# Sorting the edges of a graph network: places by column blocks and predicated copies instead of whole-row running sums

## The chip, the cores and the metric

The kernel runs on one core of one Trainium2 chip. The metric is the device time of one execution in microseconds. Three executions of the kernel before took 19527.36, 19530.09 and 19543.64 us, so the median is 19530.09 us.

## What is computed

A graph with 12500 nodes of 96 features and 212500 directed edges (100000 random pairs in both directions, and a loop at every node) goes through four graph layers: three attention layers in a chain, one query/key/value layer, two rounds of a gather-and-sum layer, and a mean layer. Each ends in a sum over the edges of a destination node. The core of one of them, and the edge list that all of them share:

```python
src = jnp.concatenate([_s, _d, _loop])
dst = jnp.concatenate([_d, _s, _loop])
_o = jnp.argsort(dst, stable=True)
src = src[_o]
dst = dst[_o]
...
e = jax.nn.leaky_relu(alpha_s[src] + alpha_d[dst], NEG_SLOPE)
ex = jnp.exp(e - m[dst])
alpha = ex / (den[dst] + 1e-16)
msg = h[src] * alpha[:, :, None]
out = jax.ops.segment_sum(msg, dst, num_segments=N)
```

The edges arrive sorted by `dst`. One layer (the query/key/value one) sums by `src`, so the kernel needs a second order of the same edges, sorted by the node tile of `src` (98 tiles of 128 nodes). Making that order on the chip is the stage that the change touches.

## The kernel before, in words

The program has two parts. `plan_edge_tiles` works out on the chip how the edges are laid out (the first 3.6 ms or so of the trace), and the layers then gather, multiply and sum with that plan. The plan is a chain of phases with a barrier of all engines between them (`phase`, whose exit waits for every engine): the edges are loaded and counted by tile (`load_ends`), then `sort_by_source` sorts them, then `lay_out` makes the tables.

`sort_by_source` holds the edges as 128 rows of `E_COLS` = 1664 columns. It has three phases.

1. The places. TensorE makes `base`, for each row and tile the place ahead of the row's first edge of the tile. Then a loop over pairs of tiles (49 iterations of two) runs on VectorE: `mask` is 1 where an edge's tile is j (L352), `running` is the running sum of the mask from `base` (L358, a scan), `masked` is their product (L365). GpSimd adds `masked` to `place` (L330). A row's edge belongs to one tile, so after 98 tiles `place` holds each edge's place in the sorted order. `mask`, `running` and `masked` have two buffers each, and semaphores (`masks_ready`, `running_ready`, `masked_ready`, `added`) order them.
2. The scatter, and the plan of the runs. VectorE first interleaves the edge's two ends into `pairs` (L379, L380). ScalarE then stages 13 columns of places and pairs at a time as integers into one of two buffers (`stage`, L563 and L564; it waits for `scattered[r]`, the landing of the 13 transfers that used the buffer before), and GpSimd issues 13 indirect transfers for each stage (L591), one for each column: 128 pairs of 8 bytes each to their places in `edge_pairs` in DRAM. There are 64 steps of two stages, 1664 transfers in all. Ahead of them GpSimd makes a few constants (L577 to L585). Beside the scatter VectorE counts the edges by the destination's tile (`count_below`), matches tiles (L390) for a product on TensorE (L504), and works out runs (L477, L490) with TensorE (L540). VectorE's last work in the phase is L495.
3. The sorted list is read back (L602), split (L614) and stored (L606, L607).

The phase of the scatter ends when the last transfer has landed and VectorE, TensorE and SyncE are done too.

What sets the order around the change is the program text of each engine, and the semaphores: every engine runs its own list in order.

Of the kernel before, what the change touches and what calls it, by code (L numbers as in the profile page):

```python
# [27 lines left out]
NT = -(-N // P)  # L28
# [20 lines left out]
E_ROWS = P  # L49
SORT_COLS = 13  # L50
SORT_STEPS = -(-E // (2 * SORT_COLS * P))
E_COLS = SORT_STEPS * 2 * SORT_COLS
E_SLOTS = E_ROWS * E_COLS
LAST_COLS = E - (E_ROWS - 1) * E_COLS
LAST_NODE = NT * P - 1
NO_NODE = NT * P
# [235 lines left out]
def sort_by_source(nc, g, b):  # L292
# [5 lines left out]
    with ExitStack() as ctx:  # L298
        def sb(name, shape, dt=F32):
            return ctx.enter_context(nc.sbuf_tensor(name, shape, dt))  # L300
# [1 line left out]
        earlier = sb("earlier", [E_ROWS, E_ROWS])  # L302
        in_tile = sb("in_tile", [E_ROWS, NT])
        base = sb("base", [E_ROWS, NT])
        mask = sb("mask", [E_ROWS, 2, E_COLS], BF16)
        running = sb("running", [E_ROWS, 2, E_COLS])
        masked = sb("masked", [E_ROWS, 2, E_COLS])
        place = sb("place", [E_ROWS, E_COLS])
        pairs = sb("pairs", [E_ROWS, E_COLS, 2], I32)
        place_stage = sb("place_stage", [E_ROWS, 2, SORT_COLS], I32)  # L310
        pair_stage = sb("pair_stage", [E_ROWS, 2, SORT_COLS, 2], I32)

        with phase(nc, "earlier_ready", "in_tile_ready", "base_summed", "base_steps",
                   "masks_ready", "running_ready", "masked_ready", "added") as (
                block, earlier_ready, in_tile_ready, base_summed, base_steps,
                masks_ready, running_ready, masked_ready, added):
            @block.gpsimd
            def _(pool):
                done = Chain(pool, earlier_ready)
                done(nc.gpsimd.memset(earlier[:], 1.0))  # L320
                done(nc.gpsimd.affine_select(out=earlier[:], in_=earlier[:], compare_op=ALU.is_gt,
                                             fill=0.0, base=0, pattern=[[1, E_ROWS]],
                                             channel_multiplier=-1))
                nc.gpsimd.memset(place[:], -1.0).then_inc(added, 2)
                with pool.Fori(0, NT // 2) as i:
                    for r in range(2):
                        j = i * 2 + r
                        pool.wait_ge(masked_ready, j + 1)
                        pool.wait_ge(added, j + 2)
                        nc.gpsimd.tensor_tensor(place[:], place[:], masked[:, r, :], ALU.add)\  # L330
                            .then_inc(added, 1)

            @block.tensor
            def _(pe):
                pe.wait_ge(earlier_ready, 2)
                pe.wait_ge(in_tile_ready, 1)
                nc.tensor.matmul(b.ps_count[0:E_ROWS, 0:NT], g.ones[0:E_ROWS, 0:E_ROWS],
                                 b.source_count[:, 0:NT], start=True, stop=False)
                nc.tensor.matmul(b.ps_count[0:E_ROWS, 0:NT], earlier[:], in_tile[:],
                                 start=False, stop=True).then_inc(base_summed, 1)  # L340

            @block.vector
            def _(dve):
                done = Chain(dve, base_steps)
                nc.vector.tensor_tensor(in_tile[:], b.source_count[:, 1:NT + 1],
                                        b.source_count[:, 0:NT], ALU.subtract).then_inc(in_tile_ready, 1)
                dve.wait_ge(base_summed, 1)
                done(nc.vector.tensor_copy(base[:], b.ps_count[0:E_ROWS, 0:NT]))
                with dve.Fori(0, NT // 2) as i:

                    for r in range(2):
                        nc.vector.tensor_scalar(  # L352
                            out=mask[:, r, :], in0=b.own_tile[:],
                            scalar1=g.iota[0:E_ROWS, bass.ds(i * 2 + r, 1)],
                            scalar2=None, op0=ALU.is_equal).then_inc(masks_ready, 1)
                    for r in range(2):
                        dve.wait_ge(masks_ready, i * 2 + r + 1)
                        nc.vector.tensor_tensor_scan(  # L358
                            out=running[:, r, :], data0=mask[:, r, :], data1=mask[:, r, :],
                            initial=base[:, bass.ds(i * 2 + r, 1)], op0=ALU.add, op1=ALU.max)\  # L360
                            .then_inc(running_ready, 1)
                    for r in range(2):
                        dve.wait_ge(running_ready, i * 2 + r + 1)
                        dve.wait_ge(added, i * 2 + r + 1)
                        nc.vector.tensor_tensor(masked[:, r, :], running[:, r, :], mask[:, r, :],  # L365
                                                ALU.mult).then_inc(masked_ready, 1)
                    dve.wait_ge(masked_ready, i * 2 + 2)

        scattered = g.scattered
        plan = run_plan_buffers(nc, ctx)  # L370
        with phase(nc, "pairs_ready", "staged", "scatter_begun", "count_steps", "iota_placed", "run_constants",
                   "tiles_matched", "tiles_counted", "run_steps", "run_given", "run_product", "runs_reached",
                   "run_starts", "run_starts_used", "runs_stored") as (
                block, pairs_ready, staged, scatter_begun, count_steps, iota_placed, run_constants,
                tiles_matched, tiles_counted, run_steps, run_given, run_product, runs_reached,
                run_starts, run_starts_used, runs_stored):
            @block.vector
            def _(dve):
                nc.vector.tensor_copy(pairs[:, :, 0], b.far_i[:]).then_inc(pairs_ready, 1)  # L379
                nc.vector.tensor_copy(pairs[:, :, 1], b.own_i[:]).then_inc(pairs_ready, 1)  # L380

                count_below(nc, b, Chain(dve, count_steps), b.far_i, b.far_tile, b.destination_count)

# [175 lines left out]
            @block.scalar  # L559
            def _(act):  # L560
                def stage(i, r):
                    cols = bass.ds((i * 2 + r) * SORT_COLS, SORT_COLS)
                    nc.scalar.activation(place_stage[:, r, :], place[:, cols], ACT.Copy).then_inc(staged, 1)  # L563
                    nc.scalar.activation(pair_stage[:, r], pairs[:, cols, :], ACT.Copy).then_inc(staged, 1)  # L564

                act.wait_ge(pairs_ready, 2)
                for r in range(2):
                    stage(0, r)
                with act.Fori(1, SORT_STEPS) as i:
                    for r in range(2):  # L570
# [1663 lines left out]
```

## Time and profile before

| | us |
|---|---|
| median of three executions | 19530.09 |
| the profiled execution | 19523.07 |
| its span | 19521.4 |
| VectorE busy | 10961.4 (56%) |
| GpSimd busy | 10712.0 (55%) |
| TensorE busy | 8572.7 (44%) |
| ScalarE busy | 1796.7 (9%) |

The profile shows one execution. Its own time is 1.7 us more than its span, and 7 us less than the median. Busy shares are averages over a long program with stages of different limits, so the stage that is changed has to be read by its own stretch of time: the loop of the places runs from about 240 to 1160 us, the scatter from about 1167 to 3267 us. "idle before" is the time that an engine stood still just ahead of the instructions of a group, with what ended it; "issue" means that it waited for nothing that the profile shows. DMA_INDIRECT rows on POOL are the time in which GpSimd makes one indirect transfer's descriptors.

### The profile page before, as it was taken

The page shows a single profiled execution, that of the slowest core. Times are in us where ns is not written, and L with a number is a line of the kernel's source. Part 1 is how long each engine was busy: PE and PEld are TensorE (multiplying, and loading weights), DVE is VectorE, ACT ScalarE, POOL GpSimd, SP SyncE. Part 2 cuts the span into 40 slices and gives each one's busy share as a digit, 9 for nine tenths or more (in the row PEclk, how much of TensorE's full clock was granted, in tenths as well). Part 3 has the DMA queues.
Part 4 walks back from the last instruction along what each step waited for, and adds up shares of the span by engine and source line. Part 5 has one row for each costly group of instructions (what it writes and reads, how often), then busy time and mean ns, then how long its engine had stood idle before and what let it go on. Part 6 is the DMA issues. An engine that isn't in the chain of part 4 may idle for free. (4 is left out here: it accounts for less than half of the span.)

```text
span 19521.4 us, 242492 instructions
## 1 busy us (share of the span) xinstructions
PE 8572.7 (44%) x55493; PEld 7168.9 (37%) x55494; DVE 10961.4 (56%) x21349; ACT 1796.7 (9%) x4271; POOL 10712.0 (55%) x10611
## 2 busy tenths in 40 slices
PE   0016100244444444453454456555345644563455
PEld 0005100244443344443444445555224522451245
DVE  8996000355555555554555566666545654665466
ACT  0000000000000000000000011111231033113300
POOL 2467775377773777747777547777104600550065
PEclk9999999555555555555555566666556755775576
DMA  0000000334443343433443433333578857875787
GB/s 7 0 1 2 1 1 12 82 104 104 104 103 68 104 104 104 104 68 103 104 105 104 80 94 99 99 99 99 136 216 243 225 149 216 250 188 158 216 252 187
DMA packets 1641217, 2192.86 MB, mean 112 GB/s; under 512 B 402376, under 2 KB 1130626, under 8 KB 1640584
## 3 DMA queue, kind: packets, MB, share of 16 engines
q0 software_dynamic: 446720, 1015.63, 22.1%
q1 hardware_dynamic: 970140, 765.62, 11.9%
q10 hardware_dynamic: 223920, 407.73, 7.7%
q14 instruction: 401, 3.28, 0.1%
q8 instruction: 36, 0.59, 0.0%
HBM read 1442.46 MB, written 475.96 MB: 98 GB/s over the span
## 5 line engine op out<-in xcount | busy, mean ns | idle before, releaser
L1372 POOL DMA_INDIRECT arena<-gat_table,idx_stage x5280 | 5219.3, 989 | 2383.1 <-issue 1659.4
L2058 POOL DMA_INDIRECT arena<-edge_rows,idx_stage x1728 | 1633.9, 946 | 4003.7 <-ACT idx_stage L2046 3523.2
L1300 PE MATMUL ps_sum<-arena 128*128 128x100 f32 x14080 | 3080.7, 408 | 499.6 <-DVE arena L1680 414.6
L1300 PEld LDWEIGHTS ps_sum<-arena 128*128 128x128 f32 x14080 | 2918.5, 316 | 568.3 <-issue 568.3
L1295 DVE TENSOR_TENSOR acc<-acc,ps_sum 128x100 f32 x7040 | 1808.5, 257 | 1449.6 <-issue 458.9
L1256 POOL DMA_INDIRECT arena<-kv_table,idx_stage x1760 | 1756.9, 998 | 764.4 <-issue 562.9
L1978 PE MATMUL ps_rows<-arena 128*128 x5280 | 1385.3, 444 | 1758.3 <-issue 1413.5
L1487 PE MATMUL ps_dst<-arena 128*128 x5280 | 757.3, 189 | 2626.5 <-DVE arena L1286 2397.8
L591 POOL DMA_INDIRECT edge_pairs<-pair_stage,place_stage x1664 | 1593.4, 958 | 508.2 <-issue 508.2
L2078 PE MATMUL ps_sum<-arena 128*128 128x96 bf16 (+1 forms) x20736 | 1335.1, 242 | 972.7 <-DVE acc L2111 913.9
L2078 PEld LDWEIGHTS ps_sum<-arena 128*128 128x128 bf16 x20736 | 1263.5, 120 | 1045.4 <-DVE acc L2111 984.8
L1487 PEld LDWEIGHTS ps_dst<-arena 128*128 128x128 bf16 x5280 | 549.1, 104 | 2944.2 <-issue 2792.5
L1978 PEld LDWEIGHTS ps_rows<-arena 128*128 128x128 bf16 x5280 | 706.1, 134 | 2436.4 <-issue 2105.3
L1286 DVE TENSOR_SCALAR arena<-dloc_rows,part_no 128x1024 bf16<-128x1024 bf16 (+1 forms) x1544 | 819.8, 531 | 1002.1 <-DMA dloc_rows<-dloc_row_dram 1001.2
L1790 PE MATMUL ps_query<-arena 128*128 x3536 | 822.0, 427 | 979.7 <-DVE arena L1286 979.7
L1942 DVE CAST acc<-ps_rows 128x1152 bf16<-128x1152 f32 x660 | 896.1, 1358 | 597.2 <-PE ps_rows L1978 597.2
L1790 PEld LDWEIGHTS ps_query<-arena 128*128 128x128 f32 x3536 | 769.8, 330 | 1016.6 <-issue 1016.6
L1535 DVE TENSOR_TENSOR arena<-arena 128x32 f32<-128x32 f32 x660 | 132.1, 200 | 1795.9 <-DMA arena<-arena 1718.6
L2100 DVE TENSOR_TENSOR arena<-ps_iota,arena 128x2048 bf16<-128x2048 f32 x432 | 989.8, 2291 | 14.9
L1947 ACT ACTIVATE acc<-ps_rows 128x1152 bf16<-128x1152 f32 x660 | 746.2, 1131 | 1313.6 <-PE ps_rows L1978 1313.6
L1272 DVE TENSOR_TENSOR arena<-ps_iota,dloc 128x1024 f32<-128x1024 f32 x660 | 801.4, 1214 | 1.0
L504 PE MATMUL run_ps_edges<-run_far_match,run_own_match 128*98 128x98 bf16 x1664 | 187.7, 288 | 1292.2 <-DVE run_far_match L390 1292.2
(287 smaller groups left out, 9936.6 us busy)
## 6 DMA issues: line engine op xcount, KB each, us to landing
edge_rows<-acc SPq DMA_DIRECT2D x660, 640.0 KB, 3.5
dloc_rows<-dloc_row_dram ACTq DMA_DIRECT2D x1555, 256.0 KB
arena<-arena SPq DMA_DIRECT2D x660, 400.0 KB
arena<-gat_table,idx_stage POOLq DMA_INDIRECT x5280
arena<-kv_table,idx_stage POOLq DMA_INDIRECT x1760
arena<-edge_rows,idx_stage POOLq DMA_INDIRECT x1728
edge_pairs<-pair_stage,place_stage POOLq DMA_INDIRECT x1664, 2.1
gat_table<-arena SPq DMA_DIRECT2D x42, 350.0 KB
```

The costliest lines, as they stand in the source:

```text
L591: nc.gpsimd.indirect_dma_start(out=g.edge_pairs[:, :], out_offset=bass.IndirectOffsetOnAxis(ap=place_stage[:, r, k:k + 1], axis=0), in_=pa ...
L1256: nc.gpsimd.indirect_dma_start(out=ring[:, r, k, 0:width], out_offset=None, in_=table[:, :], in_offset=bass.IndirectOffsetOnAxis(ap=g.idx_ ...
L1295: done(nc.vector.tensor_tensor(sums, sums, part, ALU.add))
L1300: last = nc.tensor.matmul(ps_sum[:, k // 4, (k % 4) * P:(k % 4) * P + width], onehot[:, r, k, :], rows[:, r, k, 0:width], start=True, stop ...
L1372: nc.gpsimd.indirect_dma_start(out=g.gat_ring[:, r, k, :], out_offset=None, in_=g.gat_table[:, :], in_offset=bass.IndirectOffsetOnAxis(ap= ...
L1487: last = nc.tensor.matmul(ps_dst[:, k:k + 1], g.gat_onehot_t[:, r, k, :], g.alpha_parts[:, bass.ds(node_tiles[k], 1)], start=True, stop=True)
L1790: last = nc.tensor.matmul(ps_query[:, r, k // 4:k // 4 + 1, (k % 4) * D:(k % 4 + 1) * D], g.onehot_t[:, k, :], g.query[:, bass.ds(node_til ...
L1942: return engine_copy(rows[:, r, tiles, 0:DEG], ps_rows[:, tiles, 0:DEG])
L1978: last = nc.tensor.matmul(ps_rows[:, k:k + 1, 0:DEG], g.node_onehot_t[:, r, k, :], g.parts[:, bass.ds(node_tiles[k], 1), :], start=True, s ...
L2058: nc.gpsimd.indirect_dma_start(out=bf16_ring[:, r, k].rearrange("p s w -> p (s w)"), out_offset=None, in_=g.edge_rows[:, :], in_offset=bas ...
L2078: last = nc.tensor.matmul(ps_sum[:, k, 0:end - first], g.run_onehot[:, r % 2, k * RUN + s, :], bf16_ring[:, r, k, s, first:end], start=s = ...
L2100: nc.vector.tensor_tensor(g.run_onehot[:, r % 2], ps_iota.unsqueeze(1).to_broadcast([P, SUPER * RUN, P]), g.run_local[:, r % 2].rearrange( ...
```

## The change

The places are made in `BLOCKS` = 4 blocks of 416 columns, and moved from the first phase into the second, where the scatter is. For each block VectorE loops over all 98 tiles: a mask of 416 columns, a scan whose second operand is a buffer of zeros (`nothing`) and whose output lies in PSUM (`running`, the two banks of `ps_t`), a copy of the scan's last column back into `base` (so that the next block goes on from there), and a predicated copy of the running sum into `place` where the mask is set. GpSimd's additions and the products on VectorE are gone. `base` now has the 1 taken off that the memset of `place` to -1 took off before. The two interleaving copies (`pairs`) move ahead into the first phase. ScalarE's stages wait for `blocks_sorted`: block n's stages (16 steps of two) may begin when block n's places are there. The number of indirect transfers and their order stay the same. `count_below` and what follows on VectorE come behind the fourth block.

```diff
+BLOCKS = 4
+BLOCK_STEPS = SORT_STEPS // BLOCKS
+BLOCK_COLS = E_COLS // BLOCKS
...
-        mask = sb("mask", [E_ROWS, 2, E_COLS], BF16)
-        running = sb("running", [E_ROWS, 2, E_COLS])
-        masked = sb("masked", [E_ROWS, 2, E_COLS])
+        mask = sb("mask", [E_ROWS, 2, BLOCK_COLS], BF16)
...
-                nc.gpsimd.memset(place[:], -1.0).then_inc(added, 2)
-                with pool.Fori(0, NT // 2) as i:
-                    for r in range(2):
-                        j = i * 2 + r
-                        pool.wait_ge(masked_ready, j + 1)
-                        pool.wait_ge(added, j + 2)
-                        nc.gpsimd.tensor_tensor(place[:], place[:], masked[:, r, :], ALU.add)\
-                            .then_inc(added, 1)
+                done(nc.gpsimd.memset(place[:], 0.0))
...
+                done(nc.vector.tensor_copy(pairs[:, :, 0], b.far_i[:]))
+                done(nc.vector.tensor_copy(pairs[:, :, 1], b.own_i[:]))
                 dve.wait_ge(base_summed, 1)
-                done(nc.vector.tensor_copy(base[:], b.ps_count[0:E_ROWS, 0:NT]))
...
+                done(nc.vector.tensor_scalar(out=base[:], in0=b.ps_count[0:E_ROWS, 0:NT], scalar1=-1.0,
+                                             scalar2=None, op0=ALU.add))
...
+        running = b.ps_t[0:E_ROWS, :, 0:BLOCK_COLS]
+        nothing = plan.ps_col[0:E_ROWS, 0:BLOCK_COLS]
...
-                nc.vector.tensor_copy(pairs[:, :, 0], b.far_i[:]).then_inc(pairs_ready, 1)
-                nc.vector.tensor_copy(pairs[:, :, 1], b.own_i[:]).then_inc(pairs_ready, 1)
+                Chain(dve, zero_steps)(nc.vector.memset(nothing, 0.0))
+
+                def sort_block(n):
+
+                    cols = slice(n * BLOCK_COLS, (n + 1) * BLOCK_COLS)
+                    begun = n * NT
+                    with dve.Fori(0, NT // 2) as i:
+                        for r in range(2):
+                            nc.vector.tensor_scalar(
+                                out=mask[:, r, :], in0=b.own_tile[:, cols],
+                                scalar1=g.iota[0:E_ROWS, bass.ds(i * 2 + r, 1)],
+                                scalar2=None, op0=ALU.is_equal).then_inc(masks_ready, 1)
+                        for r in range(2):
+                            dve.wait_ge(masks_ready, i * 2 + (begun + r + 1))
+                            nc.vector.tensor_tensor_scan(
+                                out=running[:, r, :], data0=mask[:, r, :], data1=nothing,
+                                initial=base[:, bass.ds(i * 2 + r, 1)], op0=ALU.add, op1=ALU.add)\
+                                .then_inc(running_ready, 1)
+                        for r in range(2):
+                            dve.wait_ge(running_ready, i * 2 + (begun + r + 1))
+                            dve.wait_ge(placed, i * 2 + (begun + r + 1))
+                            dve.sem_inc(copy_begun, 1)
+                            nc.vector.tensor_copy(base[:, bass.ds(i * 2 + r, 1)],
+                                                  running[:, r, BLOCK_COLS - 1:BLOCK_COLS]).then_inc(carried, 1)
+                            nc.vector.copy_predicated(place[:, cols], mask[:, r, :].bitcast(U16), running[:, r, :])\
+                                .then_inc(placed, 1)
+                        dve.wait_ge(carried, i * 2 + (begun + 2))
+                        dve.wait_ge(placed, i * 2 + (begun + 3))
+                    dve.sem_inc(blocks_sorted, 1)
+
+                dve.sem_inc(placed, 1)
+                for n in range(BLOCKS):
+                    sort_block(n)
...
-                act.wait_ge(pairs_ready, 2)
-                for r in range(2):
-                    stage(0, r)
-                with act.Fori(1, SORT_STEPS) as i:
-                    for r in range(2):
-                        act.wait_ge(scattered[r], i * (16 * SORT_COLS))
-                        stage(i, r)
+                for n in range(BLOCKS):
+                    act.wait_ge(blocks_sorted, n + 1)
+                    if n == 0:
+                        for r in range(2):
+                            stage(0, r)
+                    with act.Fori(max(1, n * BLOCK_STEPS), (n + 1) * BLOCK_STEPS) as i:
+                        for r in range(2):
+                            act.wait_ge(scattered[r], i * (16 * SORT_COLS))
+                            stage(i, r)
```

Two places show how the order moves. The first is VectorE's list from the barrier ahead of the places to the start of `count_below`. Before, the loop of the places (one iteration is for two tiles; of its two masks and two scans one stands here) lies ahead of the barrier (L103, L377):

```order
L348 COPY base<-ps_count 128x98
...
L352 TENSOR_SCALAR mask<-edge_own_tile,iota 128x1664
...
L358 SCALAR_TENSOR_TENSOR running<-mask,base 128x1664
...
L365 TENSOR_TENSOR masked<-running,mask 128x1664 x2
...
L103 UNCONDITIONAL_BRANCH
L377 UNCONDITIONAL_BRANCH
L379 COPY pairs<-far_i 128x1664
L380 COPY pairs<-own_i 128x1664
L256 TENSOR_SCALAR edge_node_tile_i<-far_i 128x1664
```

Now the list goes as follows; the loop's body (each of its instructions twice, once for each tile of the pair) stands there four times, once for each block, and `L260` (`count_below`) comes behind the fourth:

```order
L340 COPY pairs<-far_i 128x1664
L341 COPY pairs<-own_i 128x1664
L343 TENSOR_SCALAR base<-ps_count 128x98
L107 UNCONDITIONAL_BRANCH
...
L360 MEMSET run_ps_col 128x416
...
L368 TENSOR_SCALAR mask<-edge_own_tile,iota 128x416
...
L374 SCALAR_TENSOR_TENSOR ps_t<-mask,base,run_ps_col 128x416
...
L382 COPY base<-ps_t 128x1
L384 COPY_PREDICATED place<-mask,ps_t 128x416
```

The barrier (L107) now lies ahead of the loop, and the interleaving copies ahead of the barrier.

The second place is GpSimd's list around the same barrier. Before, the additions stood in a loop ahead of the barrier:

```order
L324 MEMSET place 128x1664
...
L330 TENSOR_TENSOR place<-place,masked 128x1664
...
L103 UNCONDITIONAL_BRANCH
...
L577 MEMSET run_zeros 98x98
```

Now there is nothing between the memset and the barrier:

```order
L324 MEMSET place 128x1664
L107 UNCONDITIONAL_BRANCH
...
L591 MEMSET run_zeros 98x98
L592 MEMSET run_beyond 98x1
...
L605 DMA edge_pairs<-pair_stage,place_stage 212992x2
```

So GpSimd has only its constants ahead of the first transfer, which waits for ScalarE's first stage, and through it for the first block.

## Rows read from the trace of the kernel before

**Rows 1.** Page: span, and busy time of the engines.
```profile
span 19521.4 us, 242492 instructions
PE 8572.7 (44%) x55493; PEld 7168.9 (37%) x55494; DVE 10961.4 (56%) x21349; ACT 1796.7 (9%) x4271; POOL 10712.0 (55%) x10611
```

**Rows 2.** Stretches: us, busy of PE, PEld, DVE, ACT, POOL, PEclk, DMA share, GB/s.
```profile
240.00:1160.00 920.00, 0.10 (x1) 0.00 (x0) 891.35 (x295) 0.00 (x0) 446.15 (x99) 1.00 0.00 0
1166.00:2056.00 890.00, 447.29 (x2834) 406.71 (x2834) 656.91 (x790) 18.22 (x108) 674.47 (x705) 1.00 0.02 1
2056.00:3268.00 1212.00, 0.00 (x0) 0.00 (x0) 0.00 (x1) 24.28 (x144) 918.90 (x960) 1.00 0.02 1
```

**Rows 3.** Groups by line, 0 to 4500 us: xcount | busy us, mean ns | idle before.
```profile
L591 POOL DMA_INDIRECT edge_pairs<-pair_stage,place_stage x1664 | 1593.4, 958 | 508.2 <-issue 508.2
L330 POOL TENSOR_TENSOR place<-place,masked 128x1664 f32<-128x1664 f32 x98 | 445.7, 4548 | 473.4 <-DVE masked L365 469.5
L352 DVE TENSOR_SCALAR mask<-edge_own_tile,iota 128x1664 bf16<-128x1664 bf16 x98 | 364.1, 3755 | 20.8 <-DVE masked L365 20.5 <-DVE base L348 0.3
L358 DVE TENSOR_TENSOR_SCAN running<-mask,base 128x1664 f32<-128x1664 bf16 x98 | 355.1, 3663 | 0.0
```

**Rows 4.** Order of time around the loop's start: start us, us, engine, line.
```profile
238.34 0.26 DVE L345 TENSOR_TENSOR in_tile<-source_count 128x98 f32<-128x98 f32 x1 [0.95 <-PEq L105]
...
240.67 1.22 DVE L352 TENSOR_SCALAR mask<-edge_own_tile,iota 128x1664 bf16<-128x1664 bf16 x2 [0.27 <-DVE base L348]
241.80 7.25 DVE L358 TENSOR_TENSOR_SCAN running<-mask,base 128x1664 f32<-128x1664 bf16 x2
```

**Rows 5.** Order of time from the loop's end to the scatter's start.
```profile
1150.59 8.95 POOL L330 TENSOR_TENSOR place<-place,masked 128x1664 f32<-128x1664 f32 x2 [9.56 <-DVE masked L365]
...
1160.33 1.03 DVE L379 COPY pairs<-far_i 128x1664 int32<-128x1664 int32 x1 [8.09 <-PEq L105]
...
1162.33 0.21 ACT L563 ACTIVATE place_stage<-place 128x13 int32<-128x13 f32 x1 [0.75 <-DVE pairs L380]
...
1166.87 1.16 POOL L591 DMA_INDIRECT edge_pairs<-pair_stage,place_stage  x1 [1.09 <-issue]
```

**Rows 6.** Order of time where VectorE's work in the scatter's phase ends.
```profile
2055.55 0.45 DVE L495 TENSOR_SCALAR run_run_row_i<-run_run_row 128x576 int32<-128x576 f32 x1
2055.81 1.02 POOL L591 DMA_INDIRECT edge_pairs<-pair_stage,place_stage  x1 [0.30 <-issue]
...
2057.14 0.96 POOL L591 DMA_INDIRECT edge_pairs<-pair_stage,place_stage  x1 [0.31 <-issue]
```

**Rows 7.** The scatter's last transfer in the order of time.
```profile
3266.35 0.96 POOL L591 DMA_INDIRECT edge_pairs<-pair_stage,place_stage  x1 [0.30 <-issue]
```

**Rows 8.** L352 alone: duration in ns, least, median and most.
```profile
L352 DVE TENSOR_SCALAR mask<-edge_own_tile,iota x98: 648/3572/4073, 240.7 to 1137.4; 128x1664 bf16<-128x1664 bf16 x98
```

**Rows 9.** Other VectorE groups of the trace by shape, for durations.
```profile
L1566 DVE TENSOR_TENSOR_SCAN arena<-arena 80x128 f32<-80x128 bf16 x528 | 218.3, 442 | 11.7
L470 DVE COPY run_super_base<-ps_t 128x576 f32<-128x576 f32 x1 | 0.8, 758 | 2.4 <-PE ps_t L529 2.4
L734 DVE TENSOR_SCALAR far_key<-ps_t 128x128 f32<-128x128 f32 x14 | 3.9, 281 | 0.0
L1201 DVE COPY alpha_dst<-ps_out 128x4 f32 x294 | 47.5, 162 | 76.5 <-PE ps_out L1173 68.4
L1720 DVE RECIPROCAL recip<-recip 128x392 f32<-128x392 f32 x3 | 7.8, 2603 | 0.1
```

**Rows 10.** L1286, a mask beside gathers of the first layers: durations in ns.
```profile
L1286 DVE TENSOR_SCALAR arena<-dloc_rows,part_no x1544: 473/486/955, 3739.8 to 18631.8; 128x1024 bf16<-128x1024 bf16 x165, 128x1024 f32<-128x1024 bf16 x28
```

**Rows 11.** Order of time, gathers beside short VectorE instructions on SBUF.
```profile
3738.99 1.11 POOL L1372 DMA_INDIRECT arena<-gat_table,idx_stage  x1 [0.30 <-issue]
...
3739.82 0.52 DVE L1286 TENSOR_SCALAR arena<-dloc_rows,part_no 128x1024 bf16<-128x1024 bf16 x1
3740.40 0.94 POOL L1372 DMA_INDIRECT arena<-gat_table,idx_stage  x1 [0.30 <-issue]
```

More of the change, by code:

```diff
@@ L53 @@
 E_SLOTS = E_ROWS * E_COLS
+BLOCKS = 4
+BLOCK_STEPS = SORT_STEPS // BLOCKS
+BLOCK_COLS = E_COLS // BLOCKS
+assert BLOCK_STEPS * BLOCKS == SORT_STEPS and BLOCK_COLS <= 512
 LAST_COLS = E - (E_ROWS - 1) * E_COLS
@@ L311, in sort_by_source @@
         pair_stage = sb("pair_stage", [E_ROWS, 2, SORT_COLS, 2], I32)
[L313 to L316, printed above, removed]
+        with phase(nc, "earlier_ready", "in_tile_ready", "base_summed", "base_steps") as (
+                block, earlier_ready, in_tile_ready, base_summed, base_steps):
             @block.gpsimd
@@ L346, in _ @@
                                         b.source_count[:, 0:NT], ALU.subtract).then_inc(in_tile_ready, 1)
+                done(nc.vector.tensor_copy(pairs[:, :, 0], b.far_i[:]))
+                done(nc.vector.tensor_copy(pairs[:, :, 1], b.own_i[:]))
                 dve.wait_ge(base_summed, 1)
-                done(nc.vector.tensor_copy(base[:], b.ps_count[0:E_ROWS, 0:NT]))
-                with dve.Fori(0, NT // 2) as i:
-                    for r in range(2):
[L352 to L355, printed above, removed]
-                    for r in range(2):
[L357 to L367, printed above, removed]
@@ L369, in sort_by_source @@
+                done(nc.vector.tensor_scalar(out=base[:], in0=b.ps_count[0:E_ROWS, 0:NT], scalar1=-1.0,
+                                             scalar2=None, op0=ALU.add))
         scattered = g.scattered
         plan = run_plan_buffers(nc, ctx)
-        with phase(nc, "pairs_ready", "staged", "scatter_begun", "count_steps", "iota_placed", "run_constants",
+        running = b.ps_t[0:E_ROWS, :, 0:BLOCK_COLS]
+        nothing = plan.ps_col[0:E_ROWS, 0:BLOCK_COLS]
+        with phase(nc, "zero_steps", "masks_ready", "running_ready", "carried", "copy_begun", "placed", "blocks_sorted",
+                   "staged", "scatter_begun", "count_steps", "iota_placed", "run_constants",
@@ L372, in sort_by_source @@
                    "tiles_matched", "tiles_counted", "run_steps", "run_given", "run_product", "runs_reached",
                    "run_starts", "run_starts_used", "runs_stored") as (
-                block, pairs_ready, staged, scatter_begun, count_steps, iota_placed, run_constants,
+                block, zero_steps, masks_ready, running_ready, carried, copy_begun, placed, blocks_sorted,
+                staged, scatter_begun, count_steps, iota_placed, run_constants,
                 tiles_matched, tiles_counted, run_steps, run_given, run_product, runs_reached,
@@ L564, in stage @@
                     nc.scalar.activation(pair_stage[:, r], pairs[:, cols, :], ACT.Copy).then_inc(staged, 1)
-                act.wait_ge(pairs_ready, 2)
-                for r in range(2):
-                    stage(0, r)
-                with act.Fori(1, SORT_STEPS) as i:
-                    for r in range(2):
-                        act.wait_ge(scattered[r], i * (16 * SORT_COLS))
-                        stage(i, r)
+                for n in range(BLOCKS):
[7 more added lines that the diff above has]
+                            stage(i, r)
             @block.gpsimd
```

## The prediction

> **What bounds the kernel now.** I read four views in turn. The page's shares come first [rows 1]: VectorE 56%, GpSimd 55%, nothing near full, so the shares say nothing about one stage. The stretches come next [rows 2]. From 240 to 1160 us VectorE is busy 891 of 920 us and GpSimd 446; no transfer moves. From 1166 to 2056 us GpSimd, VectorE and TensorE all work. From 2056 to 3268 us VectorE and TensorE do nothing, and GpSimd keeps the pace it had (919 us busy in 1212, 76%, as 674 in 890). So the second phase is set by GpSimd, and its VectorE work ends 1.2 ms too early to matter.
>
> The groups say what each engine does [rows 3]: 1664 transfers of 958 ns with 508 us of issue time between them. From the first transfer's start at 1166.87 [rows 5] to the last one's at 3266.35 [rows 7] are 2099.5 us in 1663 steps, 1.262 us each. That pace is the same with VectorE busy or idle. The loop of the places is bound by VectorE, and partly by a conflict: the mask takes 3755 ns on average [rows 3] but 648 at least [rows 8]. The two first masks, with no addition running on GpSimd, take 1.22 us together [rows 4]; later ones begin while the addition of 4548 ns runs, and last until it lets go.
>
> Today the two stages stand in a row: places until 1159.5, then barrier and constants, then 1664 transfers. The path to the end of the phase is the places, then the scatter.
>
> **The change, part by part.**
>
> *The first transfer moves ahead.* It needs the first phase, the barrier, and block 0.
>
> Phase one: VectorE starts at 238.34 [rows 4]. The interleaving copies, 1.03 us [rows 5] each, stand beside TensorE's product and run until about 240.7; `base` takes some 0.3 more. The product was ready in time for a mask at 240.67 [rows 4], so the copies cost 0.5 us here, and the 2.1 us they took on VectorE at 1160.33 are gone. The barrier took 0.8 us (additions over at 1159.54, copy at 1160.33 [rows 5]), so the second phase begins near 241.8. The memset of the zeros and the loop's start add 1 us: the first mask at 242.8.
>
> Block 0 is 49 iterations of two tiles, with four kinds of instruction, twice each:
> - Mask, 416 columns: 648 ns at 1664 columns [rows 8] and 473 at 1024 [rows 10] give 0.273 ns a column, so 0.31 us.
> - Scan: 3663 ns at 1664 [rows 3], 442 at 128 [rows 9], 2.10 ns a column, so 1.05 us.
> - Carry, one column out of PSUM: 162 ns, as the copy of four columns [rows 9].
> - Predicated copy: no row shows one. Instructions with one source, out of PSUM, take 281 ns at 128 columns and 758 at 576 [rows 9], 1.065 ns a column, so 0.59 us. Upper bound: the scan's slope, 1.05 us.
>
> Twice the sum is 4.22 us. One iteration's end costs 0.43 us as now (20.5 us of idle time in 48 [rows 3]), so 4.65. Neighbours overlap by 0.08 us (two scans in 7.25 us [rows 4]), which would take off up to 0.6; against that, the second carry waits for the first predicated copy, and more register instructions stand between short ones. I let these cancel and keep 4.65 us, with bounds of 4.0 and 5.8 (predicated copies at the scan's slope, 0.9 more, and 0.25 of gaps). 49 of them: 228 us (196 to 284).
>
> So block 0 is done at 471. ScalarE's first stage and the first issue take 0.5 us more (0.21 us an activation [rows 5]). GpSimd's constants, which now hold the first transfer until 1166.87 although ScalarE staged at 1162.33 [rows 5], lie under block 0; so does ScalarE's table load. First transfer: about 471.4 instead of 1166.87. **Gain: 695 us** (639 to 728).
>
> *GpSimd's 98 additions* (446 us [rows 3]) go, but they were beside VectorE's work; their worth is that the masks no longer wait for them, which is in the sum above.
>
> *Blocks 1 to 3* take 228 us each on VectorE, a block's scatter 32 x 13 x 1.262 = 525 us. VectorE is always ahead: block 1 is there at 699, wanted at 996. Cost nothing. If the pair of tiles took over 10.7 us (525/49) this cover would be gone.
>
> *VectorE's other work* is put back behind the fourth block. It took from 1160.33 to 2056.00 [rows 5, 6], 896 us, less 2 for the moved copies. Now: 242.8 + 4 x 228 + 894 = 2049 us. The scatter ends at 471.4 + 2100 = 2571. TensorE's waits for that work move along with it. Cost nothing, with 520 us to spare; SyncE's store of the runs comes behind L495, also before the scatter's end.
>
> *The pace of the scatter* beside masks. The masks use VectorE on SBUF alone, as L495 does: the transfer beside L495 (0.45 us) took 1.02 us in place of 0.96, and the next began 1.33 us later in place of 1.26 [rows 6]. Beside L1286 and the small casts ahead of it a gather took 1.11 instead of 0.94 [rows 11]. So a short instruction of this kind costs the running transfer 0.01 to 0.17 us. 294 masks in blocks 1 to 3, the shortest of these, at 0.04: **12 us lost** (3 to 50). All other new instructions read or write PSUM, like the 208 pairs of L390 beside the scatter now, which left the pace alone.
>
> Here a rule of the Trainium skill speaks against the change. "SBUF — State Buffer", the box on the trap in which VectorE blocks a DMA: while VectorE runs in a mode that uses both ports, GpSimd can't write descriptors at all. By that rule each mask stops GpSimd for its whole length, and the sum would be that of the second case below. Rows 6 and 11 show a part of the length (0.07 of 0.45 us), not the whole.
>
> *Behind the phase* nothing is changed; it all moves ahead.
>
> Sum against the profiled execution (19523.07, 1.7 above its span): 19523.07 - 695.5 + 12 = 18839.6, so **18840 us**. The median is 7 us above that execution, within the scatter of runs.
>
> **The rivals.**
>
> *Masks stop the scatter.* Each of the 294 masks holds GpSimd for its full 0.31 us: 91 us lost in place of 12, so 18919. For it: the mask and GpSimd's additions do exclude each other now (3755 against 648 ns). Against it: the rows above, with a sixth to a third of an instruction's length.
>
> *Masks wait for the scatter.* As a mask waits for an addition now (3.1 us more), it might wait for a transfer's descriptors. Two waits of 3.1 us make a pair 10.9 us long in blocks 1 to 3, 534 us a block. VectorE would then end the phase, at 471 + 3 x 534 + 894 = 2967, so 300 us of the gain are left: 19223. Against it: L1286 runs among gathers with a median of 486 ns and a least of 473 [rows 10].
>
> *The new loop is slow, and VectorE ends the phase (the other side).* The places and VectorE's old work now stand in one list in the scatter's phase. Its end passes 3267 when 242.8 + 4B + 894 does, at B = 532 us a block or 10.9 us a pair. With the predicated copy as the unknown, that needs 3.7 us each, 8.9 ns a column; the slowest row per column is the reciprocal, 2603 ns for 392, 6.6 ns [rows 9], which would make a pair 9.0 us and still leave a gain. At 12.2 us a pair (600 us a block) the phase would end at 3537, 270 us late: 19793.
>
> *The scatter doesn't begin early.* If the stages were held until the fourth block, the first transfer would come at 1155: 11 us gained, 19512, no change that can be told. Against it: ScalarE's first wait is for one block, and GpSimd's list has nothing of the loop ahead of its first transfer.
>
> **How the numbers follow.** Forecast 0.82; masks stop the scatter 0.11; masks wait 0.02; no early start 0.02; slow loop 0.03. The range takes the forecast's bounds: pairs of 4.0 us and 3 us lost give 18798, pairs of 5.8 us and 50 us lost give 18934; the latter also holds the second case. I widen the lower end to 18790 for a barrier or a start that costs less. Some 0.2% of the time (39 us) is what a measurement of this kernel can tell from no change. Faster by more than that: 0.82 + 0.11 + 0.02 = 0.95; within: 0.02; slower: 0.03.
>
> **What would show it.** Right: the first row of L605 near 470 us and the last near 2580; a pace of 1.26 to 1.27 us throughout; masks near 0.3 us, scans near 1.05, predicated copies near 0.6; VectorE's last work near 2050 and idle until the list is read back. Transfers of 1.1 us or more in the stretch from 470 to 1155 alone would show the second case, masks of over 1 us the third, a last VectorE row behind the last transfer the slow loop. Wrong altogether: a start of the scatter behind 700 us, or stages behind the scatter that changed their length.

## The result, and the profile after

The changed kernel took 18812.22 us (median of four executions, 18811.33 to 18817.13), the kernel before 19534.01 in the same measurement. The ratio is 0.9631, 95% interval 0.9614 to 0.9647. The forecast was 18840 us, so it lay 28 us too high, inside its range.

The profiled execution has a span of 18810.1 us, 711.3 less than before [rows 1]. The page of the changed kernel, the busy times of the engines:

```profile
span 18810.1 us, 245102 instructions
...
PE 8585.6 (46%) x55493; PEld 7174.5 (38%) x55494; DVE 10825.3 (58%) x22624; ACT 1796.8 (10%) x4271; POOL 10268.7 (55%) x10513
```

GpSimd's busy time fell by 443 us, about its 98 additions; that is not where the time went. The stretches of the changed kernel show where it went: block 0, blocks 1 to 3 beside the scatter, VectorE's other work, the rest of the scatter (columns as in [rows 2]):

```profile
240.00:458.00 218.00, 0.98 (x4) 0.73 (x4) 187.97 (x398) 1.83 (x5) 4.37 (x7) 1.00 0.00 0
458.00:1107.00 649.00, 0.00 (x0) 0.00 (x0) 567.16 (x1173) 13.16 (x78) 492.69 (x513) 1.00 0.02 1
1107.00:1943.00 836.00, 398.38 (x2610) 358.38 (x2610) 641.52 (x767) 17.20 (x102) 635.00 (x661) 1.00 0.02 1
1943.00:2566.00 623.00, 48.87 (x224) 48.30 (x224) 19.17 (x30) 12.23 (x72) 472.88 (x492) 1.00 0.02 1
```

GpSimd is 76% busy in each of the last three, as it was in both halves of the scatter before. From 240 us on only 218 us pass before the first transfer, in place of 926.

The transfers by line: least, median and most duration in ns, first and last start. The single wait for ScalarE is the one for block 0; no later block was late:

```profile
L605 POOL DMA_INDIRECT edge_pairs<-pair_stage,place_stage x1664: 955/962/1879, 458.4 to 2564.4; - x185
its engine sat idle before it (us, times) until:
  issue: 506.5, 1663
  ACT pair_stage L576: 212.7, 1
```

Against [rows 5] and [rows 7] the first transfer starts 708.5 us earlier and the last 702.0. The groups of the new loop, by line and shape (count | busy us, mean ns | idle before):

```profile
L374 DVE TENSOR_TENSOR_SCAN ps_t<-mask,base,run_ps_col 128x416 f32<-128x416 bf16 x392 | 401.7, 1068 | 0.0
...
L384 DVE COPY_PREDICATED place<-mask,ps_t 128x416 f32<-128x416 uint16 x392 | 237.3, 605 | 0.0
...
L368 DVE TENSOR_SCALAR mask<-edge_own_tile,iota 128x416 bf16<-128x416 bf16 x392 | 123.8, 356 | 83.7 <-DVE place L384 83.3 <-DVE run_ps_col L360 0.4
...
L382 DVE COPY base<-ps_t 128x1 f32 x392 | 59.7, 152 | 26.0
```

One pair of tiles of block 0 in the order of time (start, duration, engine, line), and the masks of the next pair. From mask to mask are 4.34 us:

```profile
248.91 0.57 DVE L368 TENSOR_SCALAR mask<-edge_own_tile,iota 128x416 bf16<-128x416 bf16 x2 [0.44 <-DVE place L384]
249.39 2.06 DVE L374 TENSOR_TENSOR_SCAN ps_t<-mask,base,run_ps_col 128x416 f32<-128x416 bf16 x2
251.35 0.15 DVE L382 COPY base<-ps_t 128x1 f32 x1
251.40 0.61 DVE L384 COPY_PREDICATED place<-mask,ps_t 128x416 f32<-128x416 uint16 x1
252.14 0.16 DVE L382 COPY base<-ps_t 128x1 f32 x1
252.22 0.61 DVE L384 COPY_PREDICATED place<-mask,ps_t 128x416 f32<-128x416 uint16 x1
253.25 0.57 DVE L368 TENSOR_SCALAR mask<-edge_own_tile,iota 128x416 bf16<-128x416 bf16 x2 [0.43 <-DVE place L384]
```

Where block 3 ends and `count_below` begins, two transfers are stretched, beside L260 and L262 (1.03 us each, both on SBUF alone). Here the two engines are in each other's way:

```profile
1107.56 1.55 POOL L605 DMA_INDIRECT edge_pairs<-pair_stage,place_stage  x1 [0.31 <-issue]
1107.96 1.03 DVE L260 TENSOR_SCALAR edge_node_tile_i<-far_i 128x1664 int32<-128x1664 int32 x1 [0.30 <-DVE place L384]
1109.03 1.03 DVE L262 CAST edge_far_tile<-edge_node_tile_i 128x1664 bf16<-128x1664 int32 x1
...
1109.42 1.47 POOL L605 DMA_INDIRECT edge_pairs<-pair_stage,place_stage  x1 [0.30 <-issue]
...
1111.18 0.96 POOL L605 DMA_INDIRECT edge_pairs<-pair_stage,place_stage  x1 [0.30 <-issue]
```

### The profile page after: what moved, and what is told of

The parts are those of the page before. It is cut to its first block and busy times, and to the rows that moved or that the text cites. A ratio compares the mean times of both kernels' runs of the same rounds, so it can differ in the third digit from the quotient of the medians.

```text
span 18810.1 us, 245102 instructions
## 1 busy us (share of the span) xinstructions
PE 8585.6 (46%) x55493; PEld 7174.5 (38%) x55494; DVE 10825.3 (58%) x22624; ACT 1796.8 (10%) x4271; POOL 10268.7 (55%) x10513
## 5 line engine op out<-in xcount | busy, mean ns | idle before, releaser
L1286 DVE TENSOR_TENSOR arena<-ps_iota,dloc 128x1024 f32<-128x1024 f32 x660 | 801.3, 1214 | 1.2
```

## The experiments

All times are medians of four or five executions; each ratio is to the kernel before on the same chip and in the same measurement. These ran on chips that differ by 0.15% for one kernel, so ratios are compared where the runs are not of one measurement. "First" and "last" are the starts of the first and last transfer.

| run | us | ratio, 95% interval | first | last | last less first |
|---|---|---|---|---|---|
| the change | 18812.2 | 0.9631, 0.9614 to 0.9647 | 458.4 | 2564.4 | 2106.0 |
| hold_all | 19428.6 | 0.9949, 0.9933 to 0.9966 | 1096.3 | 3196.9 | 2100.6 |
| add_on_vector | 19390.0 | 0.9931, 0.9914 to 0.9947 | 1037.9 | 3137.3 | 2099.4 |
| masks_4x | 18869.2 | 0.9664, 0.9648 to 0.9680 | 528.4 | 2647.8 | 2119.4 |
| long_mask | 18896.1 | 0.9680, 0.9664 to 0.9696 | 513.8 | 2675.1 | 2161.3 |
| run_in_sbuf | 18900.8 | 0.9668, 0.9652 to 0.9684 | 458.8 | 2642.2 | 2183.4 |
| zeros_in_sbuf | 18900.0 | 0.9678, 0.9664 to 0.9693 | 458.9 | 2667.9 | 2209.0 |
| sums_in_sbuf | 18818.0 | 0.9637, 0.9623 to 0.9652 | 458.5 | 2583.8 | 2125.3 |
| after_again | 18789.0 | 0.9623, 0.9610 to 0.9636 | 458.4 | 2559.4 | 2101.0 |
| blocks_8 | 18759.4 | 0.9596, 0.9580 to 0.9612 | 389.5 | 2491.5 | 2102.0 |
| blocks_16 | 19191.6 | 0.9816, 0.9799 to 0.9832 | 354.9 | 2455.4 | 2100.5 |
| growing | 18737.0 | 0.9581, 0.9565 to 0.9597 | 355.7 | 2456.9 | 2101.2 |
| growing_again | 18713.3 | 0.9585, 0.9571 to 0.9598 | 355.3 | 2458.1 | 2102.8 |

### Is it the overlap or the cheaper places?

```diff
+                act.wait_ge(blocks_sorted, BLOCKS)
                 for n in range(BLOCKS):
-                    act.wait_ge(blocks_sorted, n + 1)
```

> The changed kernel with one edit: ScalarE's first stage waits for all four blocks, so places and scatter stand in a row again. My theory: overlap is the bulk of the gain, the cheaper places a small part. The first transfer comes at 244 + 4 x 212.5 + 1 = about 1095 us in place of 458, the time is 18812 + 637 = 19449 us, some 85 us better than before (a block still costs about 212 us). Rival, that the cheaper places carry the gain: less than 100 us above 18812.

The first transfer came at 1096.3 and the ratio was 0.9949. Of the 3.69% that the change gives, 0.51% are left when the stages wait for all blocks. The first transfer tells the same: 70.6 of 708.5 us come from cheaper places and what lies around them, 637.9 from the overlap. The rival falls.

### Do the masks and GpSimd's additions exclude each other?

In the kernel before, the additions go to VectorE's list:

```diff
-                        nc.gpsimd.tensor_tensor(place[:], place[:], masked[:, r, :], ALU.add)\
-                            .then_inc(added, 1)
...
+                        nc.vector.tensor_tensor(place[:], place[:], masked[:, r, :], ALU.add)\
+                            .then_inc(added, 1)
```

> The kernel before, with GpSimd's additions of masked to place moved to VectorE. Theory of the conflict (a mask waits while GpSimd's addition runs): masks fall from 3755 to about 650 ns, a pair of tiles from 18.8 to 16.1 us although VectorE has 98 more additions of 1.87 us, so about 130 us less than before, 19404 us. Rival (the mask is slow by itself, or the scan beside it): masks stay near 3700 ns and the added work comes on top, 22.3 us a pair, 19707 us.

The groups of that run:

```profile
L363 DVE TENSOR_TENSOR place<-place,masked 128x1664 f32<-128x1664 f32 x98 | 185.0, 1888 | 1.7
...
L345 DVE TENSOR_SCALAR mask<-edge_own_tile,iota 128x1664 bf16<-128x1664 bf16 x98 | 59.5, 650 | 20.7 <-DVE place L363 20.5 <-DVE base L341 0.3
```

The masks fell from 3755 ns [rows 3] to 650, and the kernel became 134 us shorter with 185 us more work on its busiest engine there. Moving the additions to GpSimd had cost more than it saved. It also shows that blocks of 416 columns with predicated copies are not the quickest way to all places: the first transfer, behind all of them, comes at 1037.9 here and at 1096.3 with blocks. What blocks buy is the early start. Blocks with the additions on VectorE, in place of predicated copies, were not tried.

### What does a mask cost the transfer beside it?

Three more masks of 416 columns for each tile, written to a buffer that nothing reads (masks_4x), and one more of 1664 columns (long_mask):

```diff
+                            for k in range(3):
+                                nc.vector.tensor_scalar(
+                                    out=more[:, r, k, :], in0=b.own_tile[:, cols],
...
+                            nc.vector.tensor_scalar(
+                                out=more[:, r, :], in0=b.own_tile[:],
...
```

> The changed kernel with three more masks of 416 columns for each tile in every block, written to a buffer that nothing reads. Both theories: block 0 takes 49 x 6 x 0.25 = 74 us more, so the first transfer comes near 532 us; VectorE's last work near 2290, still ahead of the scatter's end. Theory that masks of 0.3 us cost the scatter nothing that shows: mean transfer stays at 961 to 970 ns beside the blocks, time 18812 + 74 = 18886 us, at most 18900. Rival (each mask stops GpSimd for its whole length): 882 more masks beside the scatter at 0.33 us, 291 us on top, 19177 us.

> The changed kernel with one more mask for each tile in every block, of all 1664 columns (650 ns), written to a buffer that nothing reads. Block 0 takes 49 x 2 x 0.57 = 56 us more, so 18868 us without any effect on the scatter. Theory that such an instruction costs the scatter only what it outlasts some 0.4 us by (L260 of 1.03 us cost its transfer 0.6): about 0.2 us for each of 294, 18868 + 59 = 18927 us, transfers of 1.1 to 1.2 us beside them. Rival, whole length: 191 us on top, 19059 us. Rival, no cost at any length: 18868 us.

The first transfer moved by 70 and 55 us, as masks ahead of it must. Against the 2100.6 us of hold_all, where no mask lies beside a transfer, on the same chip, the scatter was 18.8 us longer beside 1176 masks of 0.33 us: 0.016 us each. Beside 294 long masks (and the 294 short ones) it was 60.7 us longer, 0.21 us for each long one, as worked out ahead: in the trace one transfer for each pair of tiles is stretched, by 0.41 us. In the order of time of long_mask the stretched transfer is the one at the pair of long masks:

```profile
703.54 0.96 POOL L610 DMA_INDIRECT edge_pairs<-pair_stage,place_stage  x1 [0.30 <-issue]
704.37 0.33 DVE L369 TENSOR_SCALAR mask<-edge_own_tile,iota 128x416 bf16<-128x416 bf16 x1 [0.43 <-DVE place L389]
704.61 0.65 DVE L373 TENSOR_SCALAR more<-edge_own_tile,iota 128x1664 bf16<-128x1664 bf16 x1
704.80 1.37 POOL L610 DMA_INDIRECT edge_pairs<-pair_stage,place_stage  x1 [0.30 <-issue]
705.17 0.32 DVE L369 TENSOR_SCALAR mask<-edge_own_tile,iota 128x416 bf16<-128x416 bf16 x1
705.41 0.65 DVE L373 TENSOR_SCALAR more<-edge_own_tile,iota 128x1664 bf16<-128x1664 bf16 x1
```

The two expected sums start from the change's 18812 us on another chip. By ratios, long_mask lies 0.49 to 0.57% of the time before above the change (0.9680 against 0.9631 and 0.9623), 96 to 111 us where 115 were expected, and masks_4x (0.9664) 64 to 80 us where 74 were expected. The term on which the theories differ is in the table's last column, and there "whole length" (191 us) and "nothing" both fall.

The change's own 294 masks: after_again has a scatter of 2101.0 us against 2099.5 before, with L260 and L262 in it for 1.1 us. So they cost nothing that can be seen. That is not because of their length alone, as the trace of masks_4x shows. Of the 681 transfers beside its blocks 181 last more than 1.0 us, 18.7 us more in all, which is the whole loss. In each of them a mask of 0.33 us that began 0.07 us or more ahead of the transfer had still about 0.23 us to run when it started, and the transfer took 0.10 us longer. The transfer at 706.57 is one of them (the first of the three masks from 706.49 runs until 706.81):

```profile
705.54 0.80 DVE L374 TENSOR_SCALAR more<-edge_own_tile,iota 128x416 bf16<-128x416 bf16 x3
706.25 0.32 DVE L369 TENSOR_SCALAR mask<-edge_own_tile,iota 128x416 bf16<-128x416 bf16 x1
706.49 0.80 DVE L374 TENSOR_SCALAR more<-edge_own_tile,iota 128x416 bf16<-128x416 bf16 x3
706.57 1.07 POOL L611 DMA_INDIRECT edge_pairs<-pair_stage,place_stage  x1 [0.30 <-issue]
```

In after_again no mask does that. Those that meet a transfer's start begin less than 0.04 us ahead of it, and those that begin near its middle wait themselves: 73 of 292 masks beside the scatter take 0.40 to 0.50 us.

```profile
704.71 0.56 DVE L368 TENSOR_SCALAR mask<-edge_own_tile,iota 128x416 bf16<-128x416 bf16 x2 [0.43 <-DVE place L384]
704.72 0.95 POOL L605 DMA_INDIRECT edge_pairs<-pair_stage,place_stage  x1 [0.30 <-issue]
...
708.51 0.96 POOL L605 DMA_INDIRECT edge_pairs<-pair_stage,place_stage  x1 [0.30 <-issue]
709.05 0.72 DVE L368 TENSOR_SCALAR mask<-edge_own_tile,iota 128x416 bf16<-128x416 bf16 x2 [0.43 <-DVE place L384]
```

A pair of tiles takes 4.42 us in blocks 1 and 2 there, against 4.34 in hold_all, and 4.42 us are three and a half transfers of 1.262: the masks fall at the same two places of a transfer again and again. That the waiting masks hold the loop in this step is argued, not shown.

The 2106.0 us of the first profile of the change is another thing: its transfers took 962 ns at the median, with masks beside them and without (the stretch from 1950 us on has a mean of 962 too), while those of all the other runs took 958.

### Does PSUM matter?

First both buffers in SBUF, then one at a time:

```diff
-        running = b.ps_t[0:E_ROWS, :, 0:BLOCK_COLS]
-        nothing = plan.ps_col[0:E_ROWS, 0:BLOCK_COLS]
+        running = sb("running", [E_ROWS, 2, BLOCK_COLS])
+        nothing = sb("nothing", [E_ROWS, BLOCK_COLS])
...
```

> The changed kernel with the running sums and the zeros in SBUF in place of PSUM. Theory that PSUM is not what makes the loop quick: scan and predicated copy keep their lengths within 30 ns, a block stays at 208 to 216 us, time within 15 us of 18812. Rival (PSUM operands keep VectorE off what it shares with GpSimd, so SBUF ones slow the transfers or wait for them): predicated copies or transfers longer by over 100 ns beside the blocks, 18850 us or more.

> The changed kernel with only the scan's zeros in SBUF (running sums stay in PSUM), so the scan has two SBUF inputs and the predicated copy one. With both in SBUF the scatter took 2183 us in place of 2106. If it is the scan (1.07 us long) that keeps GpSimd out, nearly all of the 77 us shows here; if it is the predicated copy (0.61 us, two SBUF inputs), nothing does: scatter 2106 us. From the rows of the run with both in SBUF (1.21 us beside scans, 1.28 beside predicated copies) I expect a split: about 30 us here, scatter 2135 us.

> The changed kernel with only the running sums in SBUF (zeros stay in PSUM), so the predicated copy has two SBUF inputs and the scan one. The mirror of the run before: by the split about 50 us, scatter 2155 us; if the scan alone is the cause, 2106 us; if the predicated copy alone, 2183 us.

My theory fell on the first: VectorE's instructions kept their lengths (1068 and 612 ns), but the scatter took 2183.4 us. The split that I then expected was wrong too. The zeros alone, which give the scan two SBUF inputs, cost 108 us; the sums alone, which give the predicated copy two, cost 24. Some rows of each run's order of time, first zeros_in_sbuf, where a transfer runs into two scans and lasts 1.76 us:

```profile
703.72 2.06 DVE L374 TENSOR_TENSOR_SCAN ps_t<-mask,base,nothing 128x416 f32<-128x416 bf16 x2
703.80 1.76 POOL L605 DMA_INDIRECT edge_pairs<-pair_stage,place_stage  x1 [0.30 <-issue]
...
705.86 0.95 POOL L605 DMA_INDIRECT edge_pairs<-pair_stage,place_stage  x1 [0.30 <-issue]
```

then sums_in_sbuf, where a transfer beside the predicated copies is stretched and one beside the scans is not:

```profile
703.05 2.04 DVE L374 TENSOR_TENSOR_SCAN running<-mask,base,run_ps_col 128x416 f32<-128x416 bf16 x2
703.86 0.96 POOL L605 DMA_INDIRECT edge_pairs<-pair_stage,place_stage  x1 [0.30 <-issue]
...
705.06 0.61 DVE L384 COPY_PREDICATED place<-mask,running 128x416 f32<-128x416 uint16 x1
705.12 1.35 POOL L605 DMA_INDIRECT edge_pairs<-pair_stage,place_stage  x1 [0.30 <-issue]
```

and from run_in_sbuf, where one of each kind is stretched, by less:

```profile
701.95 2.05 DVE L374 TENSOR_TENSOR_SCAN running<-mask,base,nothing 128x416 f32<-128x416 bf16 x2
702.59 1.21 POOL L605 DMA_INDIRECT edge_pairs<-pair_stage,place_stage  x1 [0.30 <-issue]
...
703.97 0.61 DVE L384 COPY_PREDICATED place<-mask,running 128x416 f32<-128x416 uint16 x1
704.11 1.27 POOL L605 DMA_INDIRECT edge_pairs<-pair_stage,place_stage  x1 [0.30 <-issue]
```

Together they cost 82 us, less than the scan alone. The three traces, counted over all transfers beside the blocks, show why: what a transfer loses is what is left, at its start, of the instruction with two SBUF inputs that began ahead of it, less 0.15 to 0.2 us. In zeros_in_sbuf 142 transfers begin with on average 0.94 us of a scan left and last 0.74 us longer. In run_in_sbuf 146 begin with 0.43 us of a scan left (0.24 longer) and 146 with 0.48 us of a predicated copy (0.32 longer), which is 82 us in all. In sums_in_sbuf 48 begin with 0.56 us of a copy left (0.40 longer) and 48 with 0.26 (0.12 longer); the 47 copies that began 0.1 us behind a transfer's start did not stretch it. Why the transfers fall where they do in each run is not shown.

So PSUM is not what makes the loop quick, but it keeps it out of GpSimd's way. A rule of the Trainium skill, "SBUF — State Buffer", section "SBUF: two separate sides", bears on these rows: VectorE's second pair of SBUF ports is shared with GpSimd under an exclusive lock, which an instruction with two SBUF inputs takes too if GpSimd reads SBUF, and whichever instruction starts first keeps it to its end. The trace agrees on the side of the transfers: a scan of zeros from SBUF stretched them to 1.76 us, the same scan with zeros from PSUM left them at 0.96, and only an instruction that began first did so. On the other side it differs: the scans kept their 1.07 us beside transfers.

### How many blocks?

BLOCKS = 8, BLOCKS = 16, and blocks that grow:

```diff
-BLOCKS = 4
-BLOCK_STEPS = SORT_STEPS // BLOCKS
+BLOCK_STEPS = (4, 6, 14, 16, 12, 12)
+BLOCKS = len(BLOCK_STEPS)
+FIRST_STEP = [sum(BLOCK_STEPS[:n]) for n in range(BLOCKS + 1)]
...
```

> The changed kernel with 8 blocks of 208 columns. By my terms (2.10 ns a column for a scan, 1.07 for a predicated copy, 0.27 for a mask, twice each) a pair falls from 4.34 to 2.9 us, block 0 from 213 to 143 us, so the first transfer comes near 388 us and the time is 18812 - 70 = 18742 us. VectorE's eight blocks then take 1144 us and its last work is near 2290, ahead of the scatter's end at 2494. Rival (fixed costs per instruction are larger than the slopes say, or a pace that suffers from more instructions): within 20 us of 18812.

> The changed kernel with 16 blocks of 104 columns. A pair takes 2.2 us, a block 108, so the first transfer would come near 353 us, 105 us earlier than with 4 blocks. But sixteen blocks take 1725 us, VectorE's last work moves to 244 + 1725 + 898 = about 2870 us, and with it the end of the phase, which is at 2576 with 4 blocks: 18812 + 295 = 19107 us. Here VectorE ends the phase (the rival of the prediction on the other side, brought about on purpose). Rival, that VectorE's list stays out of the way: 18707 us.

> The changed kernel with six blocks of 4, 6, 14, 16, 12 and 12 steps (104 to 416 columns), so that each block is sorted while the blocks before it are scattered. A block of s steps takes 73 + 8.7 s us, its scatter 32.8 s. Block 0 takes 108 us, the first transfer comes near 353, and no later block is late (125 us against 131, then 195 against 203). VectorE's last work near 244 + 996 + 898 = 2138. Time 18812 - 105 = 18707 us. Rival, a block comes late: gaps of tens of us between transfers at 484 or 680 us and a time between 18707 and 18742.

> The changed kernel as it is, beside the next one on the same chip: a ratio of 0.963 against the kernel before.

> The kernel of growing blocks again, beside the changed kernel on the same chip: about 90 us (0.5%) less than it, by 103 us of an earlier first transfer less what the layers behind vary; a rival is that the gain is not told apart from the layers' variation (under 30 us).

The first transfers came at 389.5, 354.9 and 355.7 us, within 3 us of what was worked out. With 8 blocks the kernel is 0.35% of the time before faster than the change (0.9596 against 0.9631), 68 us where 70 were expected. With 16 blocks the last transfer starts at 2455.4, earlier than with four, and still the kernel is 1.9% slower than with four (ratios 0.9816 and 0.9631), because VectorE's list is now the end of the phase. Its last instruction there, and the transfers:

```profile
L507 DVE TENSOR_SCALAR run_run_row_i<-run_run_row x1: 450/450/450, 2941.7 to 2941.7; 128x576 int32<-128x576 f32 x1
...
L605 POOL DMA_INDIRECT edge_pairs<-pair_stage,place_stage x1664: 954/958/1704, 354.9 to 2455.4; - x185
```

The expected 2870 was 72 us too low since fixed costs weigh more in short instructions: a scan of 104 columns takes 426 ns and a mask 278, where the slopes gave 0.39 and 0.22 us. The blocks took 1805 us (243.4 to 2048.6), so 2.30 us a pair in place of 2.2.

The growing blocks were measured twice. Beside the change itself on the same chip they took 18713.3 us against 18789.0, 76 us or 0.40% less, and they are the fastest kernel of this study: 4.15% less than before. No block was late. Of the 103 us by which the first transfer is earlier, 101 are there at the last one, and 76 at the end by the medians (70 by the profiled executions). The attention layers' gathers (first to last start) take 7394 us in growing_again and 7362 in after_again, and between 7360 and 7407 over the runs, with the same instructions; what makes them vary wasn't tried and stays open. Growing blocks against 8 equal ones, on one chip, are 22 us faster (18737.0 against 18759.4), with the first and the last transfer 34 us earlier.

## Why the prediction was right, point by point

- **What bounds the two stages**: right. hold_all puts the two stages in a row again and gives back all but 0.51% of the 3.69%.
- **Block 0**: 228 us forecast, 213 measured. The mechanism and the four durations held: mask 0.33 (0.31 forecast), scan 1.07 (1.05), carry 0.15 (0.16), predicated copy 0.61 (0.59). The step that missed is the assumption that the overlap of neighbours and the gaps cancel. The gaps are short (the second carry starts 0.13 us behind the first predicated copy), so a pair takes 4.34 and not 4.65 us: 15 us. The first mask came 1.1 us later than forecast, and the first stage and issue took 0.9 us more; the first transfer came at 458.4, not 471.4.
- **Blocks 1 to 3 and VectorE's other work cost nothing**: right. ScalarE was waited for once, for block 0. L507 ended at 2005, 560 us ahead of the last transfer; forecast 2049.
- **The pace of the scatter**: 12 us forecast, about nothing measured in after_again (2101.0 against 2099.5 us) and 6.5 us in the first profile, whose transfers were 4 ns longer throughout. This term was mis-sized, inside its bounds of 3 to 50. Its 0.04 us a mask came from two transfers: the one at L495 [rows 6] had 0.19 us of that instruction left at its start and lost 0.06, as the masks of masks_4x would have it. The one at L1286 [rows 11] lost 0.17, but L1286 began 0.83 us into it, while a cast of 0.49 us had begun 0.09 us ahead of it (`3738.90 0.49 DVE L1517 CAST arena<-arena 128x392 bf16<-128x392 f32 x1`). What counts is how much of an instruction reaches across a transfer's start, and the prediction had no term for that. That the change's masks never do so is luck, as far as the prediction goes: masks of the same length cost a transfer 0.10 us in masks_4x where they did. What the prediction worked out against the change by the rule of the Trainium skill ("SBUF — State Buffer"), that each mask stops GpSimd for its whole length, does not come out in this case: no mask of 0.33 us stretched a transfer by more than 0.13. The sentence that all other new instructions leave the pace alone because they touch PSUM was right, and more depends on it than the prediction knew: with the sums and zeros in SBUF it would have been wrong by 82 us.
- **Behind the phase nothing changes**: right in kind; the layers gave another 9.3 us in the profiled run (711.3 less 702.0), less than they vary from run to run (7360 to 7407 us for the gathers).
- **Sum**: 13.0 us (first transfer), 5.5 (scatter of 2106.0 us, not 2111.5) and 9.3 (behind) make the 28 us between forecast and result.
- **The rivals**: masks that stop the scatter for their whole length fall with masks_4x (291 us forecast by it, 18.8 measured), and for the change itself (91 us forecast by it, 6.5 at most measured). Masks that wait: a quarter of them do, by little: 0.40 to 0.50 us, and over all 0.36 where they take 0.33 alone. No early start: fell at sight of the first transfer. The slow loop was brought about with 16 blocks: VectorE ends the phase there as the rival said, although even then the kernel stays faster than before.

## What to carry to other kernels

When two stages stand in a row on different engines and the first is a whole pass over data that the second takes in order, ask for the first piece only: what is left of the first stage on the path is its first piece, and a small first piece followed by growing ones beat equal ones here (76 us less than four, 22 less than eight), as each piece was ready in time. Count the total work of the splitting engine against the end of the phase, as smaller pieces cost it more (4 blocks 864 us, 16 blocks 1.8 ms). Work on VectorE beside GpSimd's indirect transfers should be short if it lies on SBUF alone, and an instruction with two inputs should read one of them from PSUM.

## What the runs showed of the hardware that was not expected

- A scan with both inputs in SBUF stretches an indirect transfer's row from 0.96 to 1.76 us at most, 108 us for 294 scans, while its own length stays at 1.07 us. With one input in PSUM it costs nothing that can be seen.
- A VectorE instruction with two SBUF inputs, or a mask on SBUF, that is already running when a transfer starts lengthens the transfer by what is left of it, less 0.13 to 0.2 us: 0.10 us for 0.23 left, 0.40 for 0.56, 0.74 for 0.94. (In long_mask a second long mask follows inside the transfer, and it lost 0.41 with about 0.46 left of the first.) Two-input instructions that begin just behind the transfer's start do not lengthen it. L260, 1.03 us on SBUF alone, lengthened its transfer by 0.59 us although it began 0.40 us into it; what decides inside a transfer stays open.
- So the cost per instruction is not in proportion to its length: 0.016 us for a mask of 0.33 us, 0.21 for one of 0.65, about 0.55 for one of 1.03.
- A predicated copy of 416 columns from PSUM to SBUF takes 606 ns, close to the 0.59 us that a plain copy's slope gives, and 612 from SBUF.
